# Down weights of all experts cast to bf16 in DRAM ahead of the routed blocks, and a new order in the first norm

### What is the reference?

```python
x = x + attention(layernorm(x))     # 8 heads of 128, RoPE, causal; scores / 128
h = layernorm(x)
shared = (silu(h @ sw1) * (h @ sw3)) @ sw2          # 1024 -> 2048 -> 1024
rw, sel = top_k(h @ router_w.T + bias, 2)           # 8 experts
moe = sum over the two experts e of  softmax(rw)[e] * (silu(h @ w1[e]) * (h @ w3[e])) @ w2[e]
x = x + moe + shared
```

### What was edited?

The buffer `sdn` is replaced by `dnb`, which holds the down weights of the shared and all routed experts as bf16. The shared weights are now cast in six pieces and the down pieces of the routed experts 0 to 5 in twelve, one at each of the steps of GpSimd's rotary additions named in `CASTS`; those of experts 6 and 7 follow in the shared blocks 2 to 9, 64 rows at a time. Every load of a down piece reads `dnb`. In the first norm, VectorE computes a tile's coefficients directly after its statistics, and the copies of xnT and V, the rotary products and the maxima, and ScalarE's copy of V, come one tile earlier in their loops. The second half of wv, wq and wk are issued behind one more normed tile each.

```diff
+CASTS = [4, 6, 8, 11, 14, 17, 20, 23, 26, 29, 32, 35, 38, 41, 44, 47, 50, 53]
-    d_sdn = nc.dram_tensor("sdn", [256, 8192], BF16).ap()
+    d_dnb = nc.dram_tensor("dnb", [NX * 2 * 128, 8192], BF16).ap()
     def dn_static(x, k):
-        return d_dn[(x * 2 + k) * 128:(x * 2 + k + 1) * 128, :]
+        return d_dnb[(x * 2 + k) * 128:(x * 2 + k + 1) * 128, :]
     def gpsimd_program(e):
         e.dma_start(out=wvo[:, 0:4096], in_=d_wv[0]).then_inc(s_wv[0], 16)
+        e.wait_ge(s_xn, 1)
         e.dma_start(out=wvo[:, 4096:8192], in_=d_wv[1]).then_inc(s_wv[1], 16)
-        e.wait_ge(s_xn, 2)
+        e.wait_ge(s_xn, 3)
         e.dma_start(out=wqs[:, :], in_=d_wq).then_inc(s_wq, 16)
-        e.wait_ge(s_xn, 4)
+        e.wait_ge(s_xn, 5)
         e.dma_start(out=wks[:, :], in_=d_wk).then_inc(s_wk, 16)
...
+        def cast(k):
+            if k < 4:
+                e.dma_start(out=d_sgu[k * 128:(k + 1) * 128, :],
+                            in_=d_gu[k * 128:(k + 1) * 128, :]).then_inc(s_pc, 16)
+            elif k < 6:
+                e.dma_start(out=d_dnb[(k - 4) * 128:(k - 3) * 128, :],
+                            in_=d_dn[(k - 4) * 128:(k - 3) * 128, :]).then_inc(s_pc, 16)
+            else:
+                ...                                            .then_inc(s_pd, 16)
         for g in range(8):
             rope_add(g)
+            if g in CASTS:
+                cast(CASTS.index(g))
...
         for g in range(8, NH * 8):
             rope_add(g)
-            if g % 8 == 7 and g < 24:
-                if g == 15:
-                    e.dma_start(out=d_sgu[0:256, :], in_=d_gu[0:256, :]).then_inc(s_pc, 16)
-                    e.dma_start(out=d_sgu[256:512, :], in_=d_gu[256:512, :]).then_inc(s_pc, 16)
-                else:
-                    e.dma_start(out=d_sdn, in_=d_dn[0:256, :]).then_inc(s_pc, 16)
+            if g in CASTS:
+                cast(CASTS.index(g))
         e.wait_ge(s_pj, NH * 8)
-        e.wait_ge(s_pc, 48)
+        e.wait_ge(s_pc, 96)
...
         for i in range(NSB):
...
+            if 2 <= i < 10:
+                r0 = 7 * 256 + (i - 2) * 64
+                e.dma_start(out=d_dnb[r0:r0 + 64, :], in_=d_dn[r0:r0 + 64, :]).then_inc(s_pd, 16)
...
             if i == 13:
                 e.wait_ge(s_rt, 1)
+                e.wait_ge(s_pd, 16 * 20)
                 for k in range(2):
                     e.dma_start(out=dn_slot(1, k), in_=dn_static(1, k)).then_inc(s_d0[k], 16)
...
                         e.indirect_dma_start(
-                            out=dn_slot(s, k), out_offset=None, in_=d_dn,
+                            out=dn_slot(s, k), out_offset=None, in_=d_dnb,
...
     def vector_program(e):
...
-        for t in range(NTT + 4):
+        for t in range(NTT + 3):
             if t < NTT:
                 ...
                 norm_stats(xt[t % 4][:, 0:512], xt[t % 4][:, 512:1024], t).then_inc(s_mv, 1)
-            if 2 <= t <= NTT + 1:
-                v = t - 2
+                norm_coeffs(0, t)
+            if 1 <= t <= NTT:
+                v = t - 1
                 e.wait_ge(s_tr, v + 1)
                 e.tensor_copy(xnT..., psb[v % 2]...).then_inc(s_xnT, 1)
-            if t < NTT:
-                norm_coeffs(0, t)
-            if 3 <= t <= NTT + 2:
-                v = t - 3
+            if 2 <= t <= NTT + 1:
+                v = t - 2
                 e.wait_ge(s_v, 2 * v + 2)
                 e.tensor_copy(V4[:, v, 4:8, 0:128], ...).then_inc(s_vd, 1)
-            if t >= 6 and (t - 6) % 4 == 0:
+            if t >= 5 and (t - 5) % 4 == 0:
                 rope_mul(...)   # two
-            if t >= 7 and (t - 7) % 4 == 0:
+            if t >= 6 and (t - 6) % 4 == 0:
                 norm_max(...)   # two
...
     def scalar_program(e):
-        for t in range(NTT + 3):
+        for t in range(NTT + 2):
...
-            if 3 <= t:
-                v = t - 3
+            if 2 <= t:
+                v = t - 2
                 e.wait_ge(s_v, 2 * v + 1)
                 e.activation(V4[:, v, 0:4, 0:128], ...).then_inc(s_va, 1)
```

More of the change, by code:

```diff
@@ L241, in build_nc @@
     s_xw = [S(f"xw{i}") for i in range(5)]
-    s_pc = S("precast")
+    s_pc, s_pd = S("precast"), S("precast_down")
     s_wm, s_x2, s_xn2 = S("wo_mm"), S("x2"), S("xn2")
@@ L343, in rope_add @@
                          dst[:, col:col + 512]).then_inc(s_sq, 1)
+        def cast(k):
[6 more added lines that the diff above has]
+            else:
+                e.dma_start(out=d_dnb[(k - 4) * 128:(k - 3) * 128, :],
+                            in_=d_dn[(k - 4) * 128:(k - 3) * 128, :]).then_inc(s_pd, 16)
         for g in range(8):
             rope_add(g)
+            if g in CASTS:
+                cast(CASTS.index(g))
         e.wait_ge(s_v, 32)
@@ L363, in gpsimd_program @@
         for k in range(2):
-            e.dma_start(out=dn_slot(0, k), in_=d_sdn[k * 128:(k + 1) * 128, :]).then_inc(s_ds[k], 16)
+            e.dma_start(out=dn_slot(0, k), in_=dn_static(0, k)).then_inc(s_ds[k], 16)
         e.wait_ge(s_lgm, NTT)
@@ L812, in vector_program @@
                               ).then_inc(s_vd, 1)
+            if t >= 5 and (t - 5) % 4 == 0:
+                rope_mul((t - 5) // 2)
+                rope_mul((t - 5) // 2 + 1)
             if t >= 6 and (t - 6) % 4 == 0:
-                rope_mul((t - 6) // 2)
-                rope_mul((t - 6) // 2 + 1)
-            if t >= 7 and (t - 7) % 4 == 0:
-                norm_max((t - 7) // 2)
-                norm_max((t - 7) // 2 + 1)
+                norm_max((t - 6) // 2)
+                norm_max((t - 6) // 2 + 1)
         for n in range(NS + 5):
```

### Where does the old version spend its time?

The page is one execution under the profiler, slowest core; times in us unless marked ns, Lnnn a source line. Parts: engine busy times, 40 slices in busy tenths (PEclk is TensorE's granted clock), DMA queues, the critical chain, the costliest instruction groups (busy, mean ns, idle before and its releaser), DMA issues.

```text
span 1889.1 us, 29773 instructions; the slowest of 8 cores (1854.8 to 1889.1 us)
## 1 busy us (share of the span) xinstructions
PE 1695.5 (90%) x9802; PEld 835.8 (44%) x9802; DVE 566.4 (30%) x1335; ACT 488.4 (26%) x785; POOL 757.3 (40%) x736
## 2 busy tenths in 40 slices
PE   3768999998989799999999998989989898999997
PEld 1334555554444344444444444444444343444443
DVE  3454555554731332222222111112212121222221
ACT  2225776776431111111111111111111111111111
POOL 0013544450000023201555555556556565566660
PEclk9889999999989899999999999999999899999999
DMA  9412894009829222327989689995989849772121
GB/s 190 139 45 45 112 112 46 2 11 339 292 79 178 51 34 30 40 34 117 159 152 164 101 133 158 145 167 82 160 137 189 141 78 171 138 129 35 25 28 30
DMA packets 98313, 208.58 MB, mean 110 GB/s; under 512 B 70510, under 2 KB 70638, under 8 KB 89984
## 3 DMA queue, kind: packets, MB, share of 16 engines
q0 software_dynamic: 80896, 171.75, 54.9%
q1 hardware_dynamic: 17280, 34.93, 6.4%
HBM read 2024.89 MB, written 54.07 MB: 1101 GB/s over the span
## 4 chain that ended last, share of the span: by engine, by line
PE 51%; DMA 15%; issue 7%; DVE 2%; ACT 2%; another core or an unknown queue 2%; POOL 1%; POOLq 0%; DVEq 0%; ACTq 0%; SPq 0%
PE ps L673 15%; PE ps L694 15%; PE ps L698 13%; DMA W<-gu,ring 9%; DMA out<-yb 3%; DMA W<-dn,ring 2%; PE ps L642 2%; PE ps L582 2%; PE ps L632 1%; ACT hb L1145 1%; PE ps L543 1%; PE ps L449 1%; PE ps L526 0%; DVE hT L1033 0%
## 5 line engine op out<-in xcount | busy, mean ns | idle before, releaser
L694 PE MATMUL ps<-W,xTb 128*128 (+1 forms) x1760 | 433.9, 391 | 56.3 <-issue 34.8
L1047 DVE TENSOR_TENSOR hb<-hb,ps 128x512 bf16<-128x512 bf16 x220 | 151.3, 688 | 1014.8 <-ACT hb L1145 513.1
L698 PE MATMUL ps<-W,xTb 128*128 (+1 forms) x1760 | 425.8, 386 | 0.0
L673 PE MATMUL ps<-W,hT 128*128 (+1 forms) x1760 | 401.5, 381 | 4.1 <-DMA W<-dn,ring 4.1
L423 POOL DMA_INDIRECT W<-gu,ring x304 | 303.1, 997 | 219.2 <-PE ps L698 88.1
L1145 ACT ACTIVATE hb<-ps 128x512 bf16<-128x512 f32 x220 | 131.4, 597 | 741.9 <-PE ps L642 527.5
L694 PEld LDWEIGHTS ps<-W,xTb 128*128 128x128 bf16 x1760 | 171.0, 100 | 250.2 <-issue 81.1
L698 PEld LDWEIGHTS ps<-W,xTb 128*128 128x128 bf16 x1760 | 175.7, 100 | 219.4 <-issue 20.7
L673 PEld LDWEIGHTS ps<-W,hT 128*128 128x128 bf16 x1760 | 168.7, 98 | 188.1 <-issue 9.3
L433 POOL DMA_INDIRECT W<-dn,ring x152 | 151.3, 996 | 148.1 <-PE ps L673 119.0
L1108 ACT ACTIVATE pT<-ps,negm 128x512 bf16<-128x512 f32 (+1 forms) x288 | 183.2, 666 | 80.7 <-PE ps L526 47.7
(11 more groups left out here) (167 smaller groups left out, 1270.5 us busy)
## 6 DMA issues: line engine op xcount, KB each, us to landing
xt<-x SPq DMA_DIRECT2D x16, 512.0 KB, 14.4
xw<-x SPq DMA_DIRECT2D x16, 512.0 KB, 6.4
sgu<-gu POOLq DMA_DIRECT2D x2, 4096.0 KB, 54.7
W<-sgu POOLq DMA_DIRECT2D x4, 2048.0 KB, 17.2
out<-x SPq DMA_DIRECT2D x16, 512.0 KB, 8.4
out<-yb POOLq DMA_DIRECT2D x16, 512.0 KB
W<-gu POOLq DMA_DIRECT2D x4, 2048.0 KB, 35.7
W<-gu,ring POOLq DMA_INDIRECT x304
```

Source lines behind the costliest of these rows:

```text
L673: mm = e.matmul(ps[5 + half][:, :], hT[c % 3][:, q * 128:(q + 1) * 128], wslice(32768 + c * 4096 + q * 1024 + half * 512, 512), start=c == ...
L694: mm = e.matmul(ps[(c % 2) * 2][:, :], xT[:, kc * 128:(kc + 1) * 128], wslice(c * 8192 + kc * 1024, 512), start=kc == 0, stop=kc == 7)
L698: mm = e.matmul(ps[(c % 2) * 2 + 1][:, :], xT[:, kc * 128:(kc + 1) * 128], wslice(c * 8192 + kc * 1024 + 512, 512), start=kc == 0, stop=kc ...
L1047: e.tensor_mul(hb[:, :], hb[:, :], ps[(c % 2) * 2 + 1][:, :]).then_inc(s_h, 1)
```

### How fast was the old version?

| What | Value |
|---|---|
| Timed runs | median 1921.21 us (1903.54, 1921.21, 2062.43) |
| Profiled execution, its own time | 1890.91 us |
| Its span, slowest core (core 3) | 1889.1 us |
| Spans of the 8 cores | 1854.8 to 1889.1 us |
| PE (TensorE) busy | 1695.5 us, 90% |
| DVE, ACT, POOL busy | 30%, 26%, 40% |
| Software DMA queue (issued by GpSimd) | 171.75 MB, 54.9% of 16 engines |
| Hardware DMA queue (issued by SyncE) | 34.93 MB, 6.4% |
| Mean busy share of the DMA engines, 125 to 520 us | 0.53 |
| the same, 610 to 860 us | 0.30 |
| the same, 1100 to 1340 us | 0.87 |

### What was predicted before the run?

The prediction took TensorE as the bound in the routed stage, with waits at expert switches. It summed 45 us off there and 5 us off the first norm, less 4 us for casts, to 46 us off: 1870 us, range 1832 to 1912.

### What happened to the run time?

The kernel now needs 3.1% more time.

The changed kernel took 1954.52 us in the median (1937.97 to 1965.57) beside 1912.38 us for the kernel before in the same comparison. The ratio is 1.031, with a 95% interval of 1.026 to 1.037: it is slower. The profiled execution has a span of 1943.2 us.

The account below looks back on a forecast made before the run.

Parts of the forecast that it names:

- The gain in the routed blocks: Routed blocks, expert switches: bf16 down pieces free about 25 us of queue time per expert; 45 of 98 us gone.
- the matmuls after a pause are slow as well: Routed blocks: eight matmuls after a wait take 3.42 us, otherwise 1.89; 1.5 us on each of 26 waits, 39 us.
- Part of the waits for gate/up pieces stayed: Routed blocks: the clash of one expert's last gate/up piece with the next one's first stays; no separate size given.
- The argument by landing times: Routed gathers: a down piece took 14.0 us from bf16 against 26.4 us from fp32, freeing about 25 us per expert.
- The fourteen additional whole casts run under attention, which needs no weights from that queue: Attention, plus eight small casts among the shared blocks sharing a queue with the accumulations: 4 us charged.
- The new order of the first norm: First norm: shortens a tile's chain, where TensorE waited 23.2 us for xnT; 5 us saved.
- The way to the other side: Casts delay shared weights, accumulations and first blocks; gate/up clash eats the gain: 1965 us; slower had chance 0.06.

### Why was the prediction wrong?

The main cause of the measured outcome is the backlog of DRAM-to-DRAM casts on the DMA engines when attention ends: the stage of output projection, second norm and router grew from 85.7 to 152.8 us. With only the last four casts moved from attention into the shared blocks (and the first norm put back in both kernels) it fell from 154.4 to about 85.5 us. The second cause is the place of the rotary products in the first norm, which, with the maxima that follow them, put the first scores at 180.7 us instead of 161.5 us; with those two alone put back they came at 143.1 us.

- **The gain in the routed blocks: right in mechanism and size.** The prediction held that down pieces at half the bytes free the gather queue at each expert switch and save 45 us. The stage lost 40 us (954.2 to 913.8), and a kernel with all the casts, but gathering fp32 again, took 951.8 us there against 916.0 us with bf16. That the matmuls after a pause are slow as well fits: the busy time of the matmuls on expert weights (three rows of the page) on the slowest core fell from 1261.2 to 1241.8 us. Part of the waits for gate/up pieces stayed, as said: 8.5 us of gather waits and 14.6 us of "issue" were left on the slowest core. The argument by landing times (26.4 against 14.0 us for a piece) overstates the cost of a piece, since two pieces were in flight together; by windows at a full DMA share, a 2.1 MB piece takes 2.1 / 167 = 12.6 us from fp32 and 2.1 / 331 = 6.3 us from bf16.
- **"The fourteen additional whole casts run under attention, which needs no weights from that queue", charged with the small ones at 4 us: this is the step that failed.** Attention did not lengthen (293.6 us against 292.7), so the sentence is true, and beside the point: the prediction did not add up whether the casts end with attention. They do not. A cast from DRAM to DRAM writes about 114 GB/s with all engines busy, 18.4 us for a piece; 18 pieces are 331 us. On the slowest core the first was issued at 145 us and attention ended at 474 us; the DMA share was 0.88 from 145 to 300 us, and the output weights also wanted the engines. So the last casts ran until about 522 us and pushed 12.6 MB of bf16 weights behind them, and the stores of the next stage, issued by SyncE, landed late among both: VectorE waited 49.5 us for one store. The weight loads alone do not do this: with four casts fewer they landed by 478 us on the same core, and no store there took over 17.4 us. The text ahead of the prediction gave attention as 125 to 500 us, which would have had room for 331 us of casts; on the slowest core of the kernel before, it runs from 158 to 450 us. In place of 4 us the term is 67 us. The trace of the kernel before had the price: its casts moved 112 GB/s in full slices.
- **The new order of the first norm, counted as 5 us saved: wrong in sign.** It held two things of opposite sign. The coefficients and copies one tile earlier, with the later weight loads, save 18 us (first scores at 143.1 us with only the rotary products and maxima put back, 161.5 us before). The rotary products and maxima one tile earlier cost 38 us (143.1 to 180.7), because VectorE, in program order, waits there for a rotation matmul that TensorE does after V (4.79 us in the group shown by the timeline), and the next tile's statistics stand behind it, so that TensorE then waits 5.53 us for that tile. The prediction looked at the chain of one tile and not at what each instruction waits for in its new place.
- **The way to the other side, named and priced at 1965 us, is near what happened (1954.5 us)**, but the chance of 0.06 that it got was not worked out from rows, and its nearness is in part luck: it had the casts holding up the shared weights and the additions into the output, where it was the stores of the output projection that landed late, and it let the gate/up waits eat the gain, which stayed. The sum as measured, by stages: +19 +1 +67 +6 -40 = +53 us.

The Trainium skill ("DMA: Bandwidth & Descriptors", section "Issuing engines are not separate DMA queues") says that DMAs started by the scalar, sync or gpsimd engine run on the same 16 DMA engines and interleave. This trace agrees: SyncE's stores of 512 KB took 14.0 us to land at most on the slowest core of the kernel before, and up to 90.7 us on that of the changed kernel, among GpSimd's casts and weight loads.

### What carries over to other kernels?

Work moved "under" a stage that does not need the engine is free only while it ends with that stage: add up bytes over the rate that the profile shows for that kind of transfer, compare with the length of the stage, and then look at who uses the same engines next, even for a small store. A conversion in DRAM adds traffic in total (here 205 MB in the software queue instead of 172); where each weight is read about once, it pays only in idle time: four casts moved into the shared blocks saved 69 us in one stage and cost 32 us in the other. When instructions are moved earlier on an engine that works in program order, check for each one what it waits for in the new place: it holds back all that stands behind it.

### What did the runs show of the hardware?

With all 16 engines busy (share 0.99 to 1.04) the bytes written per second on the slowest core depended on the kind of transfer, in stretches of 25 us: 109 to 120 GB/s for fp32 to bf16 from DRAM to DRAM, mostly 158 to 172 GB/s for fp32 in DRAM to bf16 in SBUF, 306 to 348 GB/s for bf16 to bf16 in SBUF. Counted as bytes read and written in DRAM per element (6, 4 and 2), and taken at 114, 167 and 331 GB/s, these are about 342, 334 and 331 GB/s for a core with all eight at work; that DRAM traffic is the common limit is my estimate from these rows, no run isolated it. The Trainium skill ("DMA: Bandwidth & Descriptors", section "Bandwidth") puts the DRAM side at about 358 GB/s for each of two cores that stream at once, which fits these three; single stretches of 25 us on other cores reached up to 377 GB/s.

A long backlog also reaches the issuing engine. In the changed kernel SyncE's instruction for a 256 KB store lasted 22.05 us, where it took 0.32 us before:

```profile
487.35 14.66 SPq L306 DMA_DIRECT2D out<-x  x1
502.05 22.05 SPq L308 DMA_DIRECT2D xn2d<-xn  x1
```

Full DMA engines alone did not do it. In the kernel before their share was 1.01 while the same stores were issued, and none of SyncE's instructions there lasted over 0.9 us:

```profile
455.00:500.00 45.00, 39.84 (x272) 20.12 (x271) 33.70 (x87) 20.73 (x28) 0.00 (x0) 0.96 1.01 342
```

TensorE had no matmul from about 501 to 551 us, and its granted clock went down: 0.59 and 0.50 in the two 25 us windows of the stall, the lower being the 1.2 GHz level, 0.64 in the next one and 0.91 after that.
